# Attention: where the new keys' probabilities are transposed, the order of normalisation and low halves, and the order of the loads

### Which function is being tuned?

```python
# x: 64 sequences of 32 tokens; 32 query heads, 8 key/value heads of 128; 512 cached keys per sequence
q = rope(rmsnorm(x @ Wq.T)); k = rope(rmsnorm(x @ Wk.T)); v = x @ Wv.T
kc = k_cache[block_table].reshape(bsz, L, HK, D)          # L = 512, by pages of 32
vc = v_cache[block_table].reshape(bsz, L, HK, D)
k_all = jnp.concatenate([kc, k], axis=1)                  # 512 cached keys, then 32 new ones
v_all = jnp.concatenate([vc, v], axis=1)
scores = jnp.einsum('bqhd,bkhd->bhqk', q, repeat(k_all, 4)) * SCALE
scores = jnp.where(valid, scores, -1e30)                  # valid: key number below the cached length, or new
probs = jax.nn.softmax(scores, axis=-1)
o = jnp.einsum('bhqk,bkhd->bqhd', probs, repeat(v_all, 4))
return o.reshape(bsz, seqlen, HQ * D) @ Wo.T
```

### Which lines change?

The transposed new keys (`psN`) move from the second score bank to the first of the two buffers of the ordinary transpositions, behind the cached keys' transposition of their step, and the waits go with them. On VectorE, `low` moves from in front of `norm` to behind it and behind the wait for the previous scores; that wait no longer stands inside `norm`. On the loading queue a sequence's queries are issued ahead of its keys.

```diff
--- before.py
+++ after.py
@@ -924,8 +924,8 @@
         oT = [sb(f"oT{i}", [P, G4 * ROWS]) for i in range(2)]
 
         psS = [ps(f"psS{i}", [P, 2 * BANK]) for i in range(2)]
-        psN = psS[1][:, BANK + CUT:BANK + CUT + ROWS]
         psT = [ps(f"psTp{i}", [P, L]) for i in range(2)]
+        psN = psT[0][:, 0:ROWS]
         psO = [ps(f"psO{i}", [P, G4, ROWS]) for i in range(2)]
 
         k_in = [t["k_in0"], sem("a_k_in1")]
@@ -993,6 +993,7 @@
                     sp.wait_ge(s_mm, direct)
                     sp.wait_ge(low_ready, used)
                     sp.reg_add(direct, direct, NH)
+                sp.dma_start(qst[i][:], d["qT"][bass.ds(b, 1), :, :].rearrange("a p n -> (a p) n")).then_inc(q_in[i], 16)
                 if not zero(b):
 
                     sp.load(pages, d["table"].rearrange("(o n) -> o n", o=1)[:, bass.ds(b * NPP, NPP)])
@@ -1002,7 +1003,6 @@
                                      d["kT"][bass.ds(page, 1), :, :].rearrange("a p n -> (a p) n")).then_inc(k_in[i], 16)
                 sp.dma_start(kst[i][:, NPP, :, :].rearrange("p h n -> p (h n)"),
                              d["kTn"][bass.ds(b, 1), :, :].rearrange("a p n -> (a p) n")).then_inc(k_in[i], 16)
-                sp.dma_start(qst[i][:], d["qT"][bass.ds(b, 1), :, :].rearrange("a p n -> (a p) n")).then_inc(q_in[i], 16)
 
             def new_values(g, j):
 
@@ -1081,8 +1081,6 @@
                 m, i, h = g * STEPS + l, l // NH % 2, l % NH
                 if not zero(m, 2):
                     pe.wait_ge(s_ready, m - 1)
-                if l % G4 == G4 - 1 and not zero(m, G4):
-                    pe.wait_ge(pTn_ready, g * QUADS + l // G4)
                 if h == 0:
                     turn = g * (BT // 2) + l // NH // 2 + 1
                     pe.wait_ge(q_in[i], 16 * turn)
@@ -1101,22 +1099,23 @@
                                        qst[i][:, h * ROWS:(h + 1) * ROWS], kst[i][:, some, h, :], start=True, stop=True)
                 mm.then_inc(s_mm, 1)
 
-            def transposes(g, l, last=False):
+            def transposes(g, l):
 
                 m = g * STEPS + l
                 pe.wait_ge(p_ready, m + 1)
+                if not zero(m, 2):
+                    pe.wait_ge(pT_ready, m - 1)
+                if l % G4 == 0 and not zero(m):
+                    pe.wait_ge(pTn_ready, g * QUADS + l // G4)
+                for c in range(CH):
+                    mm = pe.transpose(psT[l % 2][:, c * P:(c + 1) * P], p_sb[:, l % NH, c * P:(c + 1) * P], t["ident"][:])
+                mm.then_inc(pT_mm, 1)
                 if l % G4 == G4 - 1:
-
-                    pe.wait_ge(s_ready, m + 1 if last and l == STEPS - 1 else m + 3)
                     pe.wait_ge(pn_ready, g * QUADS + l // G4 + 1)
+                    pe.wait_ge(pT_ready, m)
                     first = l % NH - G4 + 1
                     pe.transpose(psN, pn_sb[:, first:first + G4, :].rearrange("p h s -> p (h s)"),
                                  t["ident"][:]).then_inc(pTn_mm, 1)
-                if not zero(m, 2):
-                    pe.wait_ge(pT_ready, m - 1)
-                for c in range(CH):
-                    mm = pe.transpose(psT[l % 2][:, c * P:(c + 1) * P], p_sb[:, l % NH, c * P:(c + 1) * P], t["ident"][:])
-                mm.then_inc(pT_mm, 1)
 
             def products(g, l):
 
@@ -1151,7 +1150,7 @@
                     if l + AHEAD < STEPS or not last:
                         scores(g, l + AHEAD)
                     if l + TURNED < STEPS or not last:
-                        transposes(g, l + TURNED, last)
+                        transposes(g, l + TURNED)
                     products(g, l)
 
             groups(pe, group)
@@ -1186,16 +1185,16 @@
 
             def probs_out(g, l):
                 m = g * STEPS + l
+                act.wait_ge(pT_mm, m + 1)
+                if not zero(m, 4):
+                    act.wait_ge(pv_mm, m - 3)
+                nc.scalar.activation(pT[l % 4][:], psT[l % 2][:], ACT.Copy).then_inc(pT_ready, 1)
                 if l % G4 == G4 - 1:
                     quad = g * QUADS + l // G4
                     act.wait_ge(pTn_mm, quad + 1)
                     if not zero(quad, 2):
                         act.wait_ge(pv_mm, (quad - 1) * G4)
                     nc.scalar.activation(pTn[l // G4 % 2][:], psN, ACT.Copy).then_inc(pTn_ready, 1)
-                act.wait_ge(pT_mm, m + 1)
-                if not zero(m, 4):
-                    act.wait_ge(pv_mm, m - 3)
-                nc.scalar.activation(pT[l % 4][:], psT[l % 2][:], ACT.Copy).then_inc(pT_ready, 1)
 
             for l in range(AHEAD):
                 high(0, l)
@@ -1262,8 +1261,6 @@
                 m, h = g * STEPS + l, l % NH
                 if h == 0:
                     dve.wait_ge(mask_ready, g * BT + l // NH + 2)
-                if not zero(m, NH):
-                    dve.wait_ge(pTn_mm, g * QUADS + l // G4 - 1)
                 dve.wait_ge(s_mm, m + 1)
 
             def least(g, l):
@@ -1274,13 +1271,11 @@
                                                scalar=BIG, op0=ALU.add, op1=ALU.min,
                                                accum_out=negm[:, h:h + 1]).then_inc(s_ready, 1)
 
-            def norm(g, l, scored):
+            def norm(g, l):
 
                 m, h = g * STEPS + l, l % NH
                 dve.wait_ge(e_ready, m + 1)
                 nc.vector.reciprocal(rtot[:, h:h + 1], tot[:, h:h + 1]).then_inc(r_ready, 1)
-                if scored:
-                    scores_done(g, l + 2)
                 dve.wait_ge(r_ready, m + 1)
                 nc.vector.tensor_scalar(p_sb[:, h, 0:L], p_sb[:, h, 0:L], rtot[:, h:h + 1], None, ALU.mult)\
                     .then_inc(p_ready, 1)
@@ -1302,22 +1297,25 @@
             nc.vector.memset(mask[0][:, L:W], 0.0)
             nc.vector.memset(mask[1][:, L:W], 0.0).then_inc(mask_ready, 1)
             cached_keys(0, 0)
+            low(0, 0)
             for l in range(AHEAD):
-                low(0, l)
                 if l > 1:
-                    norm(0, l - 2, True)
-                else:
-                    scores_done(0, l)
+                    norm(0, l - 2)
+                scores_done(0, l)
+                low(0, l + 1)
                 least(0, l)
-            low(0, AHEAD)
 
             def group(g, last):
                 for l in range(STEPS):
                     ahead = l + AHEAD < STEPS or not last
-                    if l + AHEAD + 1 < STEPS or not last:
+                    ends = last and l + AHEAD == STEPS - 1
+                    if ends:
+                        scores_done(g, l + AHEAD)
+                    if l + AHEAD - 2 < STEPS or not last:
+                        norm(g, l + AHEAD - 2)
+                    if ahead and not ends:
+                        scores_done(g, l + AHEAD)
                         low(g, l + AHEAD + 1)
-                    if l + AHEAD - 2 < STEPS or not last:
-                        norm(g, l + AHEAD - 2, ahead)
                     if ahead:
                         least(g, l + AHEAD)
                     if l % G4 == 0 and not zero(g * STEPS + l):
```

### Where does the old version spend its time?

One profiled execution on the slowest core, in us unless ns is written; L12 is line 12 of the kernel. 1 busy time (PEld: TensorE's weight loads), 2 busy tenths in 40 slices (PEclk: granted clock), 3 DMA queues, 4 the chain that ended last, 5 costly groups with the idle time before them and its releaser, 6 DMA issues. The chain is left out here.

```text
span 2692.1 us, 55454 instructions
## 1 busy us (share of the span) xinstructions
PE 2532.0 (94%) x15906; PEld 2190.2 (81%) x15906; DVE 1617.7 (60%) x4176; ACT 1552.8 (58%) x4367; POOL 762.5 (28%) x724
## 2 busy tenths in 40 slices
PE   6999999999989798999989999999999998999998
PEld 4555877787778798999989999999998996777776
DVE  5434555555530687888878878788777876322321
ACT  2223666666642677777767777777777764222221
POOL 5401776777750122122112211221112210010101
PEclk9999999999999899999999999999999999999999
DMA  3211333333342688888888878888778965223230
GB/s 116 80 55 55 98 94 96 107 97 94 108 136 103 204 276 263 269 274 264 278 263 263 280 254 265 269 282 265 252 252 262 302 240 195 87 87 108 78 117 20
DMA packets 366704, 485.24 MB, mean 180 GB/s; under 512 B 35552, under 2 KB 274400, under 8 KB 363888
## 3 DMA queue, kind: packets, MB, share of 16 engines
q1 hardware_dynamic: 310768, 315.59, 37.8%
q0 software_dynamic: 37376, 134.76, 14.4%
q10 hardware_dynamic: 18432, 33.56, 3.3%
HBM read 391.50 MB, written 92.27 MB: 180 GB/s over the span
## 5 line engine op out<-in xcount | busy, mean ns | idle before, releaser
L1133 PE MATMUL psO<-pT,vst 128*128 128x128 f32 x4096 | 550.4, 278 | 0.0
L1133 PEld LDWEIGHTS psO<-pT,vst 128*128 128x128 f32 x4096 | 507.6, 195 | 0.0
L1184 ACT ACTIVATE p_sb<-p_sb,negm 128x544 f32<-128x544 f32 x512 | 382.1, 746 | 114.0 <-DVE negm L1272 110.7
L1198 ACT ACTIVATE pT<-psTp 128x512 f32<-128x512 f32 x512 | 303.0, 592 | 177.7 <-PE psTp L1118 166.4
L1272 DVE CUSTOM_DVE_ANT_0 p_sb<-psS,mask 128x544 f32<-128x544 f32 x512 | 367.6, 718 | 3.0 <-PE psS L50 1.8
L1285 DVE TENSOR_SCALAR p_sb<-p_sb,rtot 128x512 f32<-128x512 f32 x512 | 250.5, 489 | 141.2 <-PE psS L50 83.8
L48 PE MATMUL psP<-whi,xThi 128*128 128x512 f32 x768 | 317.7, 414 | 11.7 <-ACT stage L833 8.0
L1118 PE MATMUL psTp<-ident,p_sb 128*128 128x128 f32 x2048 | 314.2, 277 | 3.6 <-DVE p_sb L1285 3.6
L1253 DVE TENSOR_TENSOR klo<-kst,khi 128x544 fp32r<-128x544 f32 x384 | 276.8, 721 | 59.7 <-issue 27.3
L50 PE MATMUL psP<-whi,xTlo 128*128 128x512 f32 x768 | 303.5, 395 | 0.0
L49 PE MATMUL psP<-wlo,xThi 128*128 128x512 f32 x768 | 301.9, 393 | 0.0
(11 more groups left out here) (188 smaller groups left out, 4602.9 us busy)
## 6 DMA issues: line engine op xcount, KB each, us to landing
kst<-kT_dram SPq DMA_DIRECT2D x1024, 128.0 KB
qT_dram<-stage SPq DMA_DIRECT2D x128, 256.0 KB, 2.3
qst<-qT_dram SPq DMA_DIRECT2D x64, 512.0 KB
oT_dram<-oT ACTq DMA_DIRECT2D x128, 256.0 KB, 4.4
raw<-oT_dram SPq DMA_DIRECT2D x32, 1024.0 KB, 6.1
wraw<-wqkv_dram SPq DMA_DIRECT2D x12, 1024.0 KB, 5.2
kTn_dram<-stage SPq DMA_DIRECT2D x32, 256.0 KB, 2.3
vn_dram<-stage SPq DMA_DIRECT2D x32, 256.0 KB, 2.0
```

The lines of the kernel that those rows point to most:

```text
L1133: mm = pe.matmul(out[:, l % G4, :], vst[i][:, c, h * HD:(h + 1) * HD], pT[l % 4][:, c * P:(c + 1) * P], start=(l % G4 == 0 and c == 0), st ...
L1184: nc.scalar.activation(p_sb[:, h, :], p_sb[:, h, :], ACT.Exp, bias=negm[:, h:h + 1], scale=-1.0, accum_out=tot[:, h:h + 1]).then_inc(e_rea ...
L1198: nc.scalar.activation(pT[l % 4][:], psT[l % 2][:], ACT.Copy).then_inc(pT_ready, 1)
```

### How fast was the old version?

| what | value |
|---|---|
| time, median of 3 runs | 2696.49 us (2688.62 to 2697.25) |
| the profiled execution | 2694.21 us, span 2692.1 us |
| TensorE busy over the span | 2532.0 us (94%) |
| VectorE, ScalarE busy | 1617.7 us (60%), 1552.8 us (58%) |
| 1250 to 1400 us: TensorE, VectorE, ScalarE busy | 140.41, 120.44, 112.37 of 150 us |
| the same stretch: granted clock, DMA share | 1.00, 0.83 |
| 1560 to 1570 us (a turn of the loop): TensorE busy | 6.56 of 10 us |
| the same 10 us: granted clock | 0.66 |

### What was predicted before the run?

The prediction took the matmul engine (TensorE) to set the pace in the attention stage, losing most at the loop's turns. Its sum was 2696 - 9 (turns) - 3 (queries first) = 2684 us, range 2650 to 2715 us.

### Faster or slower?

The edit saved 1.5% of the run time.

The changed kernel takes 2651.43 us (median of 4 runs, 2648.3 to 2654.09) against 2692.55 us of the kernel before on the same chip: a ratio of 0.9848, 95% interval 0.9821 to 0.9876, 41.1 us less. The forecast was 2684 us, a gain of 12 us.

The account below looks back on a forecast made before the run.

Parts of the forecast that it names:

- the sign: Whole kernel: predicted faster, with chance 0.50 of faster, 0.23 of no change, 0.27 of slower.
- a gain of 2.2 us a turn at most, partly given back, net 0.6 us: Attention loop's turn: TensorE's wait before the new keys' transposition goes, later low halves cost some back; net about 9 us.
- Inside the loop body both orders fit into the matmul engine's pace: Attention loop's ordinary steps: low half before or behind the normalisation, neither slows TensorE; no time counted.
- the strongest way to a slower kernel: Ordinary attention steps: late low halves make TensorE wait, key loads start later; 0.1 us on 512 steps, 2735 us.
- Loading the queries first: Attention loads: removes ScalarE's 21.1 us of waiting for queries, which seldom reaches TensorE; counted as 3 us gained.
- The new keys' transposition in the buffers of the ordinary transpositions: Turn of the attention loop: removes TensorE's wait for a later minimum, at most 2.2 us a turn, some 31 us.

### Why the forecast had the sign right and the size wrong

- **Main cause.** VectorE's unrolled loop over 32 steps was so long that its code was fetched again at every turn: from 1000 to 2060 us 66 packets (0.54 MB) came on a DMA queue that carries instructions. VectorE came back 2.3 to 4.5 us late and often paused again in the next minimum (17.0 us over 12 turns); TensorE stood idle and its granted clock fell (0.66 in the 10 us around one turn). The change drops one wait a step and, by its order, register instructions; the body became short enough, and 3 packets are left. What shows it as the cause: the kernel before, with nothing changed but VectorE's loop cut to 16 steps a turn, kept every wait and the old place of the transposition and took 2638.0 us against 2691.4 (ratio 0.9798), with 4 packets and neither pause. And the changed kernel with only the dropped waits put back took 2681.9 us against 2701.2 of the kernel before (0.9933; the change 0.9848), with 68 packets; with the same waits and the loop of 16 steps it took 2655.7 against 2691.4 (0.9874), with 3.
- **The two savings did different things.** Taking only the waits out of the kernel before gave 2674.2 us against 2701.2 (0.989): the 68 packets and the late return stayed, the pause in the minimum went. The changed kernel with VectorE's old order (the low half in front of the normalisation) gave 2667.1 against 2701.2 (0.9865), again with 68 packets. So most of the gain came with the shorter code although the number of packets had not fallen. The new order ended the fetches but cost pace (below); the net of the two, 0.9848 against 0.9865, is within the noise.
- **The Trainium skill bears this out.** Its page "Runtime: NRT & Kernel Launch", section "Instruction fetch mechanics", says that a taken branch whose target lies outside the window of code that an engine holds forces a fetch before execution goes on. The trace agrees: VectorE's idle time at the turns is put down to "issue", time for which the profile shows no cause (27.3 us at 10 turns), and the packets come with it. How long a body may be cannot be read from these runs.
- **The step that failed: a gain of 2.2 us a turn at most, partly given back, net 0.6 us.** The prediction reckoned what TensorE's wait in front of the new keys' transposition would give, less what the new order would take. It took VectorE's late return as fixed. In the kernel after there is no late return: TensorE's waits for the transposition and for low halves, 25.7 and 13.9 us from 1000 to 2060 us before, are both zero, and the granted clock there rose from 0.98 to 1.00. The hint stood in the trace of the kernel before: idle time put down to "issue" on the very engine that was late. For a kernel that still fetches the step itself was about right: with the waits back, the first of the two waits was gone and the other had grown to 31.6 us, 8 us less in all, or some 0.6 us a turn. That this kernel's 2681.9 us also lies near the forecast of 2684 is chance, for its slower pace (9.70 us for four steps, 9.52 before) and its better clock (1.00, 0.98 before), neither of them forecast, act against each other.
- **The range held by luck.** The measured 2651.4 us lies just above the lower end of the stated range, 2650 to 2715 us, and no term of the forecast stood for what brought it there.
- **"Inside the loop body both orders fit into the matmul engine's pace" was wrong, by a little.** With the low half behind the normalisation four steps that nothing disturbs (the median time between two transpositions of new keys) take 9.62 us, not 9.52; with the old order put back in the changed kernel it is 9.52 again. Over the stage's 128 such spans that is an estimated 13 us lost. It is the strongest way to a slower kernel that the prediction named, low halves that lose their lead, at a quarter of the 0.1 us a step that was put there.
- **Loading the queries first, counted at 3 us.** With the queries loaded last again ScalarE waits 47.6 us for them, where the kernel after has no such wait. Yet the ratio is 0.9837 against 0.9848, with intervals that overlap: no gain that the runs resolve, and 3 us is less than they could.
- **The new keys' transposition in the buffers of the ordinary transpositions** was thought to be the source of the gain. In the kernel before with the short loop the old transposition, with its wait, held up nothing. It was a wait that passed on VectorE's lateness.
- **What the balance looks like.** From 1000 to 2060 us the mean of four steps went from 10.33 to 9.94 us, though the undisturbed pace rose by 0.10: the disturbances fell from 0.81 to 0.32 us. Of what is left the most is TensorE's wait for the new values, 27.5 us against 8.3 before. The loads' order does not explain it: with the queries last it is 30.0 us. Of the eight kernels measured, in the four that fetch at every turn it is 8.3 to 14.8 us, in the four others 18.7 to 30.0 us, which suggests that the pause at the turn used to cover part of it. It is least of these four, 18.7 us, in the kernel before with the short loop. Whether the later release of the key buffers, which now wait for later low halves, adds to it was not isolated.

### What carries over to other kernels?

When an engine comes late at each turn of a loop and its idle time is put down to "issue", time for which the profile shows no cause, count the instruction packets of that stretch before anything is reordered. If they come at every turn, shorten the body of that engine's loop: half the unrolled steps and twice the turns gave here at least as much as the whole change (ratio 0.9798 against 0.9848, intervals that overlap). And a wait that costs time may only pass on another engine's delay; removing it pays what the delay leaves, not what the wait shows.

### What was not expected of the hardware?

VectorE's waits for a transposition that TensorE had long finished cost nothing visible in one order and a little in the other. With the low half in front of the normalisation four undisturbed steps took 9.52 us with such a wait at each step and 9.52 without. In the changed order they took 9.62 without, 9.70 with the waits put back, and 9.68 with the waits and the short loop; that VectorE's low half was already the last to arrive there is the likely reason. And the long loop cost time in two places of a turn, in front of the first instruction (27.3 us over 10 turns) and again in the middle of a minimum (17.0 us over 12). The second alone vanished when the waits were taken out of the kernel before, with the number of packets unchanged; both vanished, waits and all, with the short loop.
